# Expert tiles in one stream over the groups' borders, and the first bias added by a matmul with one Gelu a tile

**Trace summary.** How to read it: one execution, slowest core, us unless ns; L and a number is a source line. 1 busy time by engine, 2 the same in 40 slices (tenths; PEclk the granted TensorE clock), 3 DMA queues, 4 the chain that set the end, 5 groups by cost and what they waited for, 6 DMA issues and landing times.

```text
span 1137.3 us, 28208 instructions
## 1 busy us (share of the span) xinstructions
PE 812.4 (71%) x10145; PEld 680.0 (60%) x10145; DVE 732.3 (64%) x1310; ACT 734.9 (65%) x1554; POOL 466.6 (41%) x429
## 2 busy tenths in 40 slices
PE   3433189697876778788786888778786887887743
PEld 2221177676665666667675677667675675766641
DVE  5665067587857277577766767677765777675625
ACT  3434078686866577775776867776766786877520
POOL 5016520304751264521674083351763274441155
PEclk9999989898988678788898987989896988898955
DMA  7415526677585647859395867749493957758674
GB/s 251 151 31 124 103 53 137 115 142 125 155 141 116 102 88 141 147 126 126 101 181 122 135 122 140 123 125 123 116 171 91 156 104 142 132 131 124 133 97 97
DMA packets 300712, 143.32 MB, mean 126 GB/s; under 512 B 151651, under 2 KB 278307, under 8 KB 300067
## 3 DMA queue, kind: packets, MB, share of 16 engines
q1 hardware_dynamic: 273699, 80.68, 44.2%
q0 software_dynamic: 12544, 31.48, 10.7%
q10 hardware_dynamic: 14336, 29.37, 9.2%
HBM read 65.28 MB, written 57.28 MB: 108 GB/s over the span
## 4 chain that ended last, share of the span: by engine, by line
ACT 21%; PE 19%; DVE 15%; issue 12%; POOL 11%; DMA 11%; SPq 7%; ACTq 2%; DVEq 1%; POOLq 0%
PE ps_h L668 6%; DVE xy L1506 6%; POOL got L1327 4%; ACT hid L1102 4%; PE ps_f L683 4%; DMA k_rows<-states 3%; PE ps_a L758 2%; DVE xy L1686 2%; POOL sqx L1274 2%; POOL rows_in L1311 2%; POOL xn L1327 2%; SPq L527 2%; ACT sqx L1013 2%; ACT L1102 2%; DMA sqy<-sqx 2%
## 5 line engine op out<-in xcount | busy, mean ns | idle before, releaser
L1274 POOL TENSOR_TENSOR sqx<-sqx,sqy 128x512 f32<-128x512 f32 x64 | 98.0, 1557 | 463.3 <-ACT sqy L1014 365.4
L668 PE MATMUL ps_h<-turned,w_up 128*128 128x128 f32 x1248 | 208.0, 318 | 87.2 <-ACT turned L1095 70.5
L668 PEld LDWEIGHTS ps_h<-turned,w_up 128*128 128x128 f32 x1248 | 180.6, 222 | 122.8 <-ACT turned L1095 92.5
L1102 ACT ACTIVATE hid<-ps_h,w_up 128x128 f32<-128x128 f32 x624 | 180.2, 379 | 80.2 <-PE ps_h L668 52.7
L683 PE MATMUL ps_f<-w_res,hid 128*128 x1248 | 191.8, 303 | 5.5 <-ACT turned L1095 3.3
L683 PEld LDWEIGHTS ps_f<-w_res,hid 128*128 128x128 f32 x1248 | 175.8, 217 | 12.8 <-issue 10.8
L1327 POOL DMA_INDIRECT got<-rows_out,row_of x104 | 118.1, 1135 | 98.7 <-DMA rows_out<-turned 64.2
L1311 POOL DMA_INDIRECT rows_in<-xn,row_of x128 | 132.7, 1036 | 38.6 <-issue 38.3
L758 PE MATMUL ps_a<-k_rows,q_rows 128*32 128x16 f32 x4096 | 101.2, 247 | 43.1 <-DMA k_rows<-states 39.3
L758 PEld LDWEIGHTS ps_a<-k_rows,q_rows 128*32 128x32 f32 x4096 | 98.5, 209 | 45.8 <-DMA k_rows<-states 40.8
L1755 DVE COPY w_up<-w_res 128x516 f32 x156 | 82.7, 547 | 55.8 <-ACT hid L1102 32.3
(11 more groups left out here) (250 smaller groups left out, 1527.1 us busy)
## 6 DMA issues: line engine op xcount, KB each, us to landing
states<-xy ACTq DMA_DIRECT2D x32, 512.0 KB
k_rows<-states SPq DMA_DIRECT2D x128, 128.0 KB
x_tile<-rows_in SPq DMA_DIRECT2D x156, 64.0 KB, 2.8
rows_out<-turned SPq DMA_DIRECT2D x156, 64.0 KB
q_rows<-states SPq DMA_DIRECT2D x128, 64.0 KB
sqy<-sqx POOLq DMA_DIRECT2D x16, 448.0 KB, 4.3
sqy<-sqx POOLq DMA_DIRECT2D x16, 384.0 KB, 3.2
rows_in<-v_rows SPq DMA_DIRECT2D x2, 2496.0 KB, 10.2
```

Of the source, the lines that this page charges most:

```text
L668: last = nc.tensor.matmul(ps_h[:, c, :], w_up[:, n % WS, c * P:(c + 1) * P], turned[:, x_turn(n) % FS, 0, :], start=True, stop=True)
L1102: act.activation(hid[:, n % 2, c, :], ps_h[:, c, :], ACT.Gelu, bias=w_up[:, n % WS, HID + c:HID + c + 1]).then_inc(hidden_ready.sem, 1)
L1274: pool.tensor_tensor(out_, a, b, op).then_inc(sig.sem, 1)
```

**Timings so far.**

| | before |
| --- | --- |
| median of three runs | 1137.66 us (1126.71 to 1140.32) |
| the profiled execution: time, span | 1139.05 us, 1137.3 us |
| TensorE matmul busy | 812.4 us (71%) |
| TensorE weight loads busy | 680.0 us (60%) |
| ScalarE busy | 734.9 us (65%) |
| VectorE busy | 732.3 us (64%) |
| GpSimd busy | 466.6 us (41%) |
| granted TensorE clock, 140 to 1075 us | 0.87 of full speed |

**Task.**

```python
topk_scores, topk_idx = jax.lax.top_k(x_flat @ Wg, 2)
topk_w = softmax(topk_scores)          # cw: the weights at the chosen experts, else 0
for e in range(8):
    h = gelu(x_flat @ W1[e] + b1[e], approximate=False)   # 128 -> 512
    y = y + cw[:, e:e + 1] * (h @ W2[e] + b2[e])          # 512 -> 128
out = x + attention(xn) + y            # xn = layernorm(x), x: (16, 512, 128) f32
```

**Modification.** Tiles of all groups are one stream: a tile's first layer, its turned rows and its load no longer stop at a group's last tile. Loads of a new group's first tiles are issued eight tiles ahead, as for all others, or, where the rows are scattered later than that, at the beginning of the step after the scatter. The first bias leaves the activation: b1 is split into three bf16 parts, and a bf16 matmul of 96 rows and 512 columns (four of the 32 rows of each part hold a chunk of b1, a fifth holds b2, and `chunk_of` is 1 where a row belongs to a chunk of columns) opens the accumulation of all four chunks. One Gelu of 512 columns then replaces four of 128. The second bias uses the same parts, with 96 rows in place of 3. The copy of W1 to the ring `w_up` is 512 columns in place of 516, and its buffer is free after the first layer and not after the Gelu. The parts are made on GpSimd at the start; the round trip of b2's parts through DRAM goes.

```diff
-UP = HID + HC
+UP = HID
         def x_turn(n):
-            return n // TILES * (TILES + 2) + n % TILES
+            return n
+
+        def loaded_late(m):
+            g = m // TILES
+            scatter_step = -1 if g == 0 else g * GROUP - 2
+            if m < XT:
+                return 0
+            return scatter_step + 1 if tile_step[m - XT] <= scatter_step else None
...
             def tile_rows(k, at):
                 for n in step_tiles.get(k, [])[at:at + 1]:
-                    s = n % TILES
                     store_tile(n)
-                    if s + XT < TILES:
+                    if n + XT < NTILES and loaded_late(n + XT) is None:
                         load_rows(n + XT)
-                open_group(k, at + 1)
...
-            for part in range(3):
-                sp.dma_start(b2_parts[:, part, :], b_parts[32 * part:32 * part + E, QKV + C:QKV + 2 * C]).then_inc(b2_split, 16)
-            sp.wait_ge(b2_split, 48)
-            sp.dma_start(b2_res[:], b2_parts.rearrange("e r c -> r e c")).then_inc(experts_in, 16)
...
-                open_group(k, 0)
+                load_deferred(k)
...
             def tile_up(n):
-                pe.wait_ge(turn_copied.sem, turn_copied.value(x_turn(n)))
-                pe.wait_ge(up_copied.sem, up_copied.value(n))
+                e = expert_of[n] = pe.value_load(tile_expert[0:1, g % GS, s:s + 1], min_val=0, max_val=E - 1)
                 if n >= 1:
                     pe.wait_ge(hidden_ready.sem, hidden_ready.value(n - 1))
+                nc.tensor.matmul(ps_h.rearrange("p c n -> p (c n)"), bias_parts[:, bass.ds(e, 1), :].rearrange("r e p -> r (e p)"),
+                                 chunk_of.rearrange("r c n -> r (c n)"), start=True, stop=False)
+                pe.wait_ge(turn_copied.sem, turn_copied.value(x_turn(n)))
+                pe.wait_ge(up_copied.sem, up_copied.value(n))
                 for c in range(HC):
                     last = nc.tensor.matmul(ps_h[:, c, :], w_up[:, n % WS, c * P:(c + 1) * P],
-                                            turned[:, x_turn(n) % FS, 0, :], start=True, stop=True)
+                                            turned[:, x_turn(n) % FS, 0, :], start=False, stop=(c == HC - 1))
                 last.then_inc(hidden_psum.sem, 1)
...
             def first_layers(k, at):
                 for n in step_tiles.get(k, [])[at:at + 1]:
-                    if n % TILES + 1 < TILES:
+                    if n + 1 < NTILES:
                         tile_up(n + 1)
...
             def second_layers(k, at):
                 for n in step_tiles.get(k, [])[at:at + 1]:
-                    if n % TILES + 2 < TILES:
+                    if n + 2 < NTILES:
                         tile_turn(n + 2, x_turned)
                     tile_down(n)
-                open_group(k, at + 1)
...
             def gelu(n):
                 act.wait_ge(hidden_psum.sem, hidden_psum.value(n))
                 if n >= 2:
                     act.wait_ge(turn_psum.sem, turn_psum.value(y_turn(n - 2)))
-                for c in range(HC):
-                    act.activation(hid[:, n % 2, c, :], ps_h[:, c, :], ACT.Gelu,
-                                   bias=w_up[:, n % WS, HID + c:HID + c + 1]).then_inc(hidden_ready.sem, 1)
+                act.activation(hid[:, n % 2], ps_h[:], ACT.Gelu).then_inc(hidden_ready.sem, 1)
...
+            bias_rows = bias_parts.rearrange("r e p -> r (e p)")
+            pool.wait_ge(small_in, 96)
+            pool.tensor_copy(bias_rows, b1_in).then_inc(b1_split, 1)
+            pool.wait_ge(b1_split, 1)
+            pool.tensor_tensor(bias_rowst, b1_in, bias_rows, ALU.subtract).then_inc(b1_split, 1)
...
+                dve.tensor_copy(chunk_of[:], bc_last(chunk_sum[:, 0:HC], P)).then_inc(chunk_made, 1)
+                dve.tensor_copy(ones_parts[:], chunk_sum[:, HC:HC + 1].to_broadcast([96, P])).then_inc(chunk_made, 1)
...
                 if m >= WS:
-                    dve.wait_ge(hidden_ready.sem, hidden_ready.value(m - WS))
+                    dve.wait_ge(hidden_psum.sem, hidden_psum.value(m - WS))
```

More of the change, by code:

```diff
@@ L125, in build @@
     out_dram = out.rearrange("b s c -> (b s) c")
-    b2_parts = nc.dram_tensor("b2_parts", [E, 3, C], BF16, kind="Internal").ap()
     states = nc.dram_tensor("states", [STATES, P, BT], F32, kind="Internal").ap()
@@ L174, in build @@
         w_gate = sb("w_gate", [P, E])
-        b_parts = sb("b_parts", [96, QKV + 2 * C], BF16)
-        ones_parts = sb("ones_parts", [3, P], BF16)
+        b_parts = sb("b_parts", [96, QKV + C], BF16)
+        ones_parts = sb("ones_parts", [96, P], BF16)
         pick = sb("pick", [96, P], BF16)
@@ L271, in build @@
         w_up = sb("w_up", [P, WS, UP])
-        b2_res = sb("b2_res", [3, E, C], BF16)
+        bias_parts = sb("bias_parts", [96, E, P], BF16)
+        chunk_sum = sb("chunk_sum", [96, HC + 1])
+        chunk_of = sb("chunk_of", [96, HC, P], BF16)
         x_tile = sb("x_tile", [P, XT, C])
@@ L280, in build @@
         wout_rows = hid.rearrange("p a c n -> p (a c n)")[:, QKV:QKV + C]
-        b1_rows = turned[0:E * HC, 0, 0, :]
-        b_in = got[0:96].rearrange("p k t c -> p (k t c)")[:, 0:QKV + 2 * C]
-        b_rest = u[0:96].rearrange("p h n -> p (h n)")[:, 0:QKV + 2 * C]
+        b1_in, bias_rowst = (yacc[0:96, 2 * n:2 * n + 2].rearrange("p k t c -> p (k t c)") for n in range(2))
+        b_in = got[0:96].rearrange("p k t c -> p (k t c)")[:, 0:QKV + C]
+        b_rest = u[0:96].rearrange("p h n -> p (h n)")[:, 0:QKV + C]
         ps_h = psum("ps_h", [P, HC, P])
@@ L295, in build @@
         bias_split = sem("bias_split")
+        b1_cleared = sem("b1_cleared")
+        b1_split = sem("b1_split")
+        chunk_made = sem("chunk_made")
         small_in = sem("small_in")
@@ L298, in build @@
         rows_cleared = [sem(f"rows_cleared_{n}") for n in range(GI)]
-        b2_split = sem("b2_split")
         experts_in = sem("experts_in")
@@ L403, in build @@
         hidden_psum = signal("hidden_psum")
-        hidden_ready = signal("hidden_ready", HC)
+        hidden_ready = signal("hidden_ready")
         added_step = signal("added_step", 2)
@@ L470, in load_base @@
                     sp.wait_ge(stored.of(k), stored.value(k - YS))
+                elif k == 0:
+                    sp.wait_ge(b1_split, 6)
                 src = x_dram[k * BT:(k + 1) * BT, :].rearrange("(t p) c -> p t c", p=P)
@@ L535, in load_mixed, with load_deferred @@
                     sp.dma_start(meas[32 * s:32 * s + 32].rearrange("p t (i d) -> p (t i) d", d=HD), src[s]).then_inc(mixed_loaded, 16)
[L537 to L542, removed]
+            def load_deferred(k):
+                for m in range(NTILES):
+                    if loaded_late(m) == k:
+                        load_rows(m)
             def tile_rows(k, at):
                 for n in step_tiles.get(k, [])[at:at + 1]:
-                    s = n % TILES
                     store_tile(n)
-                    if s + XT < TILES:
+                    if n + XT < NTILES and loaded_late(n + XT) is None:
                         load_rows(n + XT)
-                open_group(k, at + 1)
             load_first(0)
@@ L572, in _ @@
             sp.dma_start(b_in[:, QKV:QKV + C], b_out.unsqueeze(0).to_broadcast([96, C])).then_inc(bias_in, 16)
-            sp.dma_start(b_in[:, QKV + C:QKV + 2 * C], b2.unsqueeze(0).to_broadcast([96 // E, E, C])).then_inc(bias_in, 16)
-            sp.dma_start(b1_rows, b1.rearrange("e (c p) -> (e c) p", p=P)).then_inc(small_in, 16)
+            sp.wait_ge(b1_cleared, 1)
+            for row in (0, 32, 64):
+                sp.dma_start(b1_in[row:row + HC].rearrange("c (e p) -> c e p", p=P),
+                             b1.rearrange("e (c p) -> c e p", p=P)).then_inc(small_in, 16)
+                sp.dma_start(b1_in[row + HC:row + HC + 1], b2.rearrange("e c -> (e c)").unsqueeze(0)).then_inc(small_in, 16)
             sp.wait_ge(zeroed, 1)
@@ L581, in _ @@
             clear(1)
-            sp.wait_ge(bias_split, 11)
-            for part in range(3):
-                sp.dma_start(b2_parts[:, part, :], b_parts[32 * part:32 * part + E, QKV + C:QKV + 2 * C]).then_inc(b2_split, 16)
-            sp.wait_ge(b2_split, 48)
-            sp.dma_start(b2_res[:], b2_parts.rearrange("e r c -> r e c")).then_inc(experts_in, 16)
             for k in STEPS:
@@ L648, in _ @@
             nc.tensor.matmul(ps_k[:, 0:120], ones[0:1, :], prow[:], start=True, stop=True).then_inc(setup_psum, 1)
-            pe.wait_ge(small_in, 16)
-            nc.tensor.transpose(ps_a[:, 0, 0:E * HC], b1_rows, ident[0:E * HC, 0:E * HC]).then_inc(setup_psum, 1)
             pe.wait_ge(ones_made, 2)
@@ L660, in tile_turn @@
                 nc.tensor.transpose(ps_f[:, 0, :], x_tile[:, n % XT, :], ident[:]).then_inc(sig.sem, 1)
+            expert_of = {}
             def tile_up(n):
-                pe.wait_ge(turn_copied.sem, turn_copied.value(x_turn(n)))
-                pe.wait_ge(up_copied.sem, up_copied.value(n))
```

(74 more changed lines are left out.)

**Estimate beforehand.** No single engine was taken to bound the kernel; tile latency across TensorE and ScalarE and stalls between tiles counted. Gelu 24 plus borders 15 minus bias matmul 10 gave about 29 us less, 1109 us, between 1080 and 1140.

**After the run.** The kernel now needs 1.5% less time.

The changed kernel takes 1114.51 us (median of four runs, 1112.46 to 1114.86) against 1136.33 us for the kernel before on the same chip (1126.71 to 1140.32). The ratio is 0.9853, with a 95% interval of 0.9817 to 0.989: 1.5% faster, about 17 us by the ratio and 22 us by the medians; what follows goes by the ratio, which has the interval. The profiled execution took 1114.86 us, its span is 1113.1 us, and its granted clock was 0.862 against 0.870 before.

What follows compares the result with a forecast made beforehand.

Steps and rivals of the forecast that it cites:

- The borders: At the three later group borders, about 24 us of TensorE's waits for cold first tiles go, 15 us on the path.
- adverse case: Next group's rows awaited ahead of attention's loads in the DMA queue, bias matmul wholly on TensorE's path: about 1165 us.
- The Gelu: One 512-column activation per tile replaces four: about 85 us less ScalarE time, about 24 us of it on the path.
- The bias matmul: One added 512-column matmul per tile on TensorE, at most 71 us, partly during waits for turned rows: 10 us on path.
- The start: Setup about balances: a DRAM round trip goes, and GpSimd's added work comes in an idle stretch.

**Why the direction was right and the size was not.**

The main cause of the measured gain is that tiles run over the groups' borders without emptying the pipeline. With that part alone, added to the kernel before, the time was 1110.89 us, a ratio of 0.9847 (0.9801 to 0.9893); with the bias matmul and the single Gelu alone it was 1127.93 us, a ratio of 0.9993 (0.9968 to 1.0018). The full change measures 0.9853 (0.9817 to 0.989), so the second half adds nothing to the first that could be measured.

**The borders: the mechanism right, the size met in part by luck.** The prediction took 15 us of TensorE's 24 us of border waits as time on the path, and joining the borders alone gained 17 us. That is a net figure of two larger ones. Against the kernel with only the bias matmul and the single Gelu, on the same chip, the steps with the three borders became 25.5 us shorter, and the step ahead of the last border became 11.1 us longer, a loss that the sum had at nothing. It comes from a wait of TensorE, 14.4 us in the full change, for the last group's first tile, with the attention's pattern (its first matmuls of the block) behind that wait. The scatter of these rows ended at 823.6 us, the tile's load was issued at 829.4, and its turn ran at 834.1. Moving one tile, and one of the late loads with it, so that the pattern comes first, brought another 8.5 us (ratio 0.9778, 0.9741 to 0.9814). The prediction's adverse case was near this: it had the new rows ahead of the attention's loads in the DMA queue. In the trace they stand behind them, and the order of TensorE's list is what the run shows to cost time; what an earlier load would give stays open.

**The Gelu: this step failed.** The prediction took half of the Gelu's 48 us on the chain of waits, 24 us, as a saving on the path. The busy time fell as forecast, from 180.2 to 97.7 us, but the part of the change that holds it gained 0.8 us of 1128.16, where 24 less 10 for the bias matmul were forecast. Two costs eat into it: about 5.5 us for the bias matmul (next paragraph) and about 5 us at the start. The rest, some 13 us by this sum, is an estimate of what was never on a path of its own. Another pair of runs on one chip points the same way: joined borders and the single Gelu without the bias matmul took 1105.63 us, joined borders alone 1110.89, which puts the Gelu's worth at about 5 us, or 10 with the start's 5 added, where 24 were counted; the intervals of these two overlap. With the Gelu shortened and the borders as before, ScalarE's share of the chain fell from 21% to 12% and TensorE, VectorE and GpSimd rose from 45% to 56% together, and the time stayed. That the path passed to them is read from the chain; no run shows it by itself. A share of the chain says which work was last, not by how much the next one was earlier. Putting four Gelus back in place of one, which costs ScalarE 26 us, moved the ratio from 0.9853 to 0.9888 with overlapping intervals, too little to decide.

**The bias matmul: the size possible, its reason mostly not.** It was to cost 10 us on the path out of at most 71, because it would run while TensorE waits for the turned rows. Without it (the first bias left out) the ratio was 0.9804 (0.9741 to 0.9867), about 5.5 us less; the intervals overlap, so the size is loose. It filled little of that wait. The wait for the turned rows did fall from 70.5 to 3.5 us, but the matmul itself now waits 60.1 us for the Gelu of the tile before, and TensorE's idle time ahead of a tile's first layer, all causes together, is 87.0 us after and 87.2 before; without the matmul it is 97.4, so about 10 us were filled. The term was also smaller than its busy time of 63.4 us: in the 131 tiles where the trace shows the first layer to follow without a wait, it began 0.25 us on average after the matmul's start, an estimate of 39 us for 156 tiles.

**The start: missed.** The prediction let the setup balance, with GpSimd's new work, the split of the biases, in an idle stretch. GpSimd was idle there, but VectorE was not: while GpSimd split the biases, VectorE's operations of 0.3 to 0.5 us took 1.0 to 2.3 us, and the first block's pattern came 4.6 us later than before. With the split moved behind those operations it came 5.5 us earlier than in the change. The ratio of that run, 0.9833 (0.9787 to 0.9879), is too loose to show it in the total time.

So 24 + 15 - 10, 29 us, was forecast, and about 17 came: all of it from the borders, and next to nothing from the rest. That the time lies in the stated range of 1080 to 1140 us says little of the mechanism, as that range holds the kernel before too. The 1165 us of the adverse case isn't the sum of its own terms: 71 us for the matmul in place of 10, all else as counted, gives about 1170.

**What to carry to other kernels.**

A saving on an engine is worth only what the next path leaves of it. Where several engines are each about two thirds busy, as here, an instruction's share of the chain (48 us for the Gelu) may hide that next to nothing is left. Look for places where a stream runs dry: in 14 us around the first border of the kernel before (361 to 375 us), TensorE was busy for 1.0 us, VectorE for 2.9, ScalarE for 0.3 and GpSimd not at all, so little other work of the engines stood there to take the saving away. At the second border, in 5.3 us, VectorE was busy for 4.4, so not every border is so empty. When work is moved ahead in an in-order list, check what then stands behind a wait that isn't yet met: one tile moved was worth half as much as joining three borders.

**What the runs showed of the hardware.**

At the start of the kernel, GpSimd's elementwise work held VectorE's small operations up until it was done: a 128x305 operation with two tensor inputs took 0.48 us with GpSimd's split moved away and 1.19 to 2.27 us beside it, and one with a single tensor input 0.32 us against 1.03 and 2.12. The Trainium skill, "SBUF — State Buffer", section "SBUF: two separate sides", says that the two engines share a port pair under an exclusive lock, held for a whole instruction, for VectorE operations in a two-port mode, or with two SBUF inputs against a GpSimd operation that reads SBUF. The trace agrees: each of VectorE's five operations ended 0.17 to 0.33 us after the GpSimd operation that had begun before it.

A bias column costs the activation time of its own: the 128x128 Gelu took 379 ns with one and 292 ns without, 87 ns less. The Trainium skill, "ScalarE: Activation LUTs", section "What ACT_TABLE_LOAD costs", gives about 93 ns for each such operand; the measurement agrees nearly. Of the 82 us of busy time that the Gelu lost here, 56 came from that and 26 from joining four instructions into one.
